# Row maxima of the first attention over 1024 columns at once, on a pair of PSUM banks, in place of two halves on alternating banks

### Which function is being tuned?

```python
x = x + L0_xattn(layernorm(x), ctx)      # the block that the change touches
x = x + L0_ffn(layernorm(x))             # 8 experts of rank 16
x = x + L1_xattn(layernorm(x), ctx)      # 32 heads of width 128, 4 kv heads
x = x + L1_ffn(layernorm(x))             # 64 experts of rank 8

def L0_xattn(hidden, enc):
    x = rmsnorm(hidden, ln_w)
    q = einsum('bqd,hd->bqh', x, wq)     # 32 heads
    k = einsum('bkd,hd->bkh', enc, wk)   # 8 heads, each used by 4 query heads
    v = einsum('bkd,hd->bkh', enc, wv)
    scores = einsum('bhqd,bhkd->bhqk', q, k) / sqrt(32)
    attn = softmax(scores)               # over 1024 context rows
    return einsum('bqh,dh->bqd', einsum('bhqk,bhkd->bhqd', attn, v), wo)
```

### What was edited?

An item is now all 1024 columns of a query tile: two products, into bank 0 and bank 1, and one reduction over both banks. There are 16 items in a group in place of 32. One item stands at the beginning of each slot, before the scores; in the query projection one stands behind every second chunk of three products. `item0` counts by `NI0`, and `mx0_done` starts at 1 in place of 2.

```diff
--- before.py
+++ after.py
@@ -81,7 +81,7 @@
 KVL = 8 * 16
 LAG0, LAG1 = 4, 2
 RP0, RE0 = 4, 2
-NI0 = 2 * GT
+NI0 = GT
 NDV = 35
 
 
@@ -138,7 +138,7 @@
         mr = sb("mr", [P, TT, 14], F32)
         ex0 = sb("ex0", [P, TT, E0], F32)
         comb = sb("comb", [P, TT, E0], F32)
-        half0 = sb("half0", [P, R0, TT, 2], F32)
+        half0 = sb("half0", [P, R0, TT, 1], F32)
         nm0 = sb("nm0", [P, R0 * TT, 2], F32)
         nmp = sb("nmp", [P, 2 * R0, TT], F32R)
         sum0 = sb("sum0", [P, R0 * T // P], F32)
@@ -330,7 +330,7 @@
 
         def item_bank(g, k):
 
-            return SB0 + (g * NI0 + k) % 2
+            return slice(SB0, SB0 + 2)
 
         def split0(g, j, u):
 
@@ -353,22 +353,12 @@
 
         def ahead0(g, i):
 
-            if i < 10:
-                q, first, second, third = g + 1, [2 * i + 12], [2 * i + 13], []
-            elif i == 10:
-                return [], [], [(g + 2, 0)] if g + 2 < KV0 else []
-            else:
-                q = g + 2
-                first, second, third = [([], [1], [2]), ([3], [4], [5]), ([6], [7], []), ([8], [9], []), ([10], [11], [])][i - 11]
-            return [[(q, k) for k in ks] if q < KV0 else [] for ks in (first, second, third)]
+            q, k = (g + 1, i + 6) if i < 10 else (g + 2, i - 10)
+            return [[(q, k)] if q < KV0 else [], [], []]
 
         def early0(n):
 
-            if n < 2 * GT:
-                return [(0, n)]
-            if n == 2 * GT + 3:
-                return [(1, 0)]
-            return [(1, n - 2 * GT - 4)] if n > 2 * GT + 4 else []
+            return [divmod(n // 2, GT)] if n % 2 == 0 and n // 2 < GT + 6 else []
 
         def sum0_count(b, g, j):
 
@@ -829,16 +819,18 @@
 
                 def max_scores0(g, k):
 
-                    j, t, half = k // (2 * TT), k // 2 % TT, k % 2
-                    if t == 0 and half == 0:
+                    j, t = divmod(k, TT)
+                    if t == 0:
                         pe.wait_ge(q_packed[g % 2][j], b * (KV0 // 2 * 48) + (g // 2 + 1) * 48)
                         if j == 0:
                             pe.wait_ge(k_packed[g % 2], b * (KV0 // 2 * 48) + (g // 2 + 1) * 48)
                             if g == 0:
                                 wait_acc(A_Q0 + 2)
                     pe.wait_ge(mx0_done, item0(b, g, k) + 1)
-                    pe.matmul(ps[:, item_bank(g, k), :], qp[0:NK0, g % 2, j, :].rearrange("p (n t) -> p t n", t=TT)[:, t, :],
-                              kp[0:NK0, g % 3, half * 512:(half + 1) * 512], start=True, stop=True).then_inc(s0_ready, 1)
+                    for half in range(2):
+                        mm = pe.matmul(ps[:, SB0 + half, :], qp[0:NK0, g % 2, j, :].rearrange("p (n t) -> p t n", t=TT)[:, t, :],
+                                       kp[0:NK0, g % 3, half * 512:(half + 1) * 512], start=True, stop=True)
+                    mm.then_inc(s0_ready, 1)
 
                 def stream0(items):
 
@@ -1506,7 +1498,7 @@
             v.sem_inc(acc_evac, 1)
             v.sem_inc(act_done, 1)
             v.sem_inc(qt_lo, 1)
-            v.sem_inc(mx0_done, 2)
+            v.sem_inc(mx0_done, 1)
             v.sem_inc(o0_free, H0 + 2)
             for i in range(2):
                 v.memset(wrp[i][:, :, :].bitcast(F32), 0.0).then_inc(dve_c, 1)
@@ -1606,13 +1598,13 @@
                 xt_split(0)
                 def max0(g, k):
 
-                    j, t, half = k // (2 * TT), k // 2 % TT, k % 2
-                    v.wait_ge(s0_ready, b * (2 * NT0) + (g * 2 * GT + k + 1))
-                    v.tensor_reduce(half0[:, j, t, half:half + 1], ps[:, item_bank(g, k), :], X, ALU.max).then_inc(mx0_done, 1)
+                    j, t = divmod(k, TT)
+                    v.wait_ge(s0_ready, item0(b, g, k) + 1)
+                    v.tensor_reduce(half0[:, j, t, :], ps[:, item_bank(g, k), :].rearrange("p a n -> p (a n)"), X, ALU.max).then_inc(mx0_done, 1)
 
                 def join_max0(g):
 
-                    v.wait_ge(mx0_done, item0(b, g, 2 * GT) + 2)
+                    v.wait_ge(mx0_done, item0(b, g, NI0) + 1)
                     v.sem_inc(dve_steps, 1)
                     halves = half0[:, :, :, :].rearrange("p j t a -> p (j t) a")
                     high = nmp[:, 0:R0, :].rearrange("p j t -> p (j t)")
@@ -1631,7 +1623,7 @@
 
                     for g, k in items:
                         max0(g, k)
-                        if k == 2 * GT - 1:
+                        if k == NI0 - 1:
                             join_max0(g)
 
                 for g in range(KV0):
```

### Where does the old version spend its time?

The page is one execution under the profiler, slowest core; times in us unless marked ns, Lnnn a source line. Parts: engine busy times, 40 slices in busy tenths (PEclk is TensorE's granted clock), DMA queues, the critical chain, the costliest instruction groups (busy, mean ns, idle before and its releaser), DMA issues.

```text
span 3587.2 us, 42797 instructions
## 1 busy us (share of the span) xinstructions
PE 3488.3 (97%) x16544; PEld 2786.8 (78%) x16544; DVE 1820.9 (51%) x2476; ACT 1732.0 (48%) x2399; POOL 1243.9 (35%) x648
## 2 busy tenths in 40 slices
PE   7999999999999999999889999999999999999998
PEld 6777677788888888887677776777888888888876
DVE  4777232355355455454457773224554544544544
ACT  3488622455355455454225885224554544544542
POOL 4688743201201201201356897432022022021022
PEclk9999999999999999999999999999999999999999
DMA  4211233311212212201252113343121121121112
GB/s 155 68 40 41 95 115 130 120 36 52 72 30 65 62 27 68 59 21 33 76 174 59 47 30 107 115 147 100 27 74 54 27 75 53 27 80 48 22 44 71
DMA packets 220795, 246.17 MB, mean 69 GB/s; under 512 B 46417, under 2 KB 154961, under 8 KB 220561
## 3 DMA queue, kind: packets, MB, share of 16 engines
q1 hardware_dynamic: 220592, 243.44, 23.0%
HBM read 197.64 MB, written 33.16 MB: 64 GB/s over the span
## 4 chain that ended last, share of the span: by engine, by line
PE 90%; DVE 5%; ACT 2%; DMA 1%; POOL 1%; issue 1%; SPq 0%; DVEq 0%; ACTq 0%
PE ps L751 22%; PE ps L753 22%; PE ps L752 22%; PE ps L881 9%; PE ps L916 3%; PE ps L840 3%; PE ps L892 3%; PE ps L914 2%; PE ps L913 2%; DVE stats L1544 1%; ACT e L1306 1%; PE ps L815 1%; DVE x L1588 1%; DVE act L1555 1%; DVE half L1611 1%
## 5 line engine op out<-in xcount | busy, mean ns | idle before, releaser
L1150 ACT ACTIVATE ph<-ps 128x512 fp32r<-128x512 f32 x768 | 460.0, 599 | 756.5 <-PE ps L881 756.4
L1380 POOL TENSOR_TENSOR gl<-graw,gh 128x1024 fp32r<-128x1024 f32 (+1 forms) x204 | 421.5, 2066 | 761.3 <-ACT gh L1150 761.1
L1536 DVE TENSOR_TENSOR pl<-ps,ph 128x512 fp32r<-128x512 f32 x768 | 511.7, 685 | 325.3 <-ACT ph L1150 323.9
L1380 POOL TENSOR_TENSOR qwl<-qraw,qwh 128x1024 fp32r<-128x1024 f32 x64 | 154.0, 2406 | 1427.6 <-ACT qwh L1150 1427.6
L1753 DVE TENSOR_REDUCE nmax<-ps 128x1 f32<-128x1536 f32 x256 | 450.0, 1758 | 386.9 <-PE ps L753 386.7
L1150 ACT ACTIVATE gh<-graw 128x1024 fp32r<-128x1024 f32 (+1 forms) x204 | 188.4, 924 | 694.1 <-PE ps L753 673.9
L881 PEld LDWEIGHTS ps<-ident,e 128*128 128x128 f32 x3072 | 381.8, 141 | 101.7 <-issue 1.8
L881 PE MATMUL ps<-ident,e 128*128 128x128 f32 x3072 | 458.6, 272 | 0.9 <-ACT e L1306 0.9
L1380 POOL TENSOR_TENSOR pl<-e,ph 128x1024 fp32r<-128x1024 f32 x184 | 437.0, 2390 | 64.5 <-ACT ph L1225 64.5
L1306 ACT ACTIVATE e<-ps,nmax 128x1536 f32<-128x1536 f32 x256 | 394.2, 1540 | 115.5 <-DVE nmax L1753 115.5
L1611 DVE TENSOR_REDUCE half<-ps 128x1 f32<-128x512 f32 x512 | 348.2, 690 | 137.9 <-PE ps L840 131.9
(11 more groups left out here) (184 smaller groups left out, 6454.6 us busy)
## 6 DMA issues: line engine op xcount, KB each, us to landing
graw<-in_wo_dram SPq DMA_DIRECT2D x80, 512.0 KB, 3.3
qraw<-in_wq_dram SPq DMA_DIRECT2D x64, 512.0 KB, 5.1
craw<-in_ctxT_dram SPq DMA_DIRECT2D x32, 512.0 KB, 3.6
rb<-inv1s SPq DMA_DIRECT2D x64, 256.0 KB, 4.2
graw<-in_w_kv_dram SPq DMA_DIRECT2D x48, 256.0 KB, 2.7
graw<-in_wq_dram SPq DMA_DIRECT2D x16, 512.0 KB, 4.3
qp<-qh SPq DMA_DIRECT2D x128, 64.0 KB, 2.0
graw<-in_wbase_dram SPq DMA_DIRECT2D x16, 512.0 KB, 3.3
```

What stands on the lines that cost most here:

```text
L1150: return sc.activation(o, i, ACT.Copy, scale=scale)
L1380: return po.tensor_tensor(o, i, h.bitcast(F32), ALU.subtract)
L1536: return v.tensor_tensor(o, i, h.bitcast(F32), ALU.subtract)
```

### How fast was the old version?

| what | value |
|---|---|
| time, median of 3 | 3588.65 us |
| the profiled execution: its time, its span | 3588.93 us, 3587.2 us |
| PE busy | 3488.3 us, 97% of the span |
| DVE busy | 1820.9 us, 51% |
| ACT busy | 1732.0 us, 48% |
| POOL busy | 1243.9 us, 35% |
| chain that ended last | PE 90%, DVE 5%, ACT 2% |
| reductions of halves, line 1611 | 512, 348.2 us busy, mean 690 ns |
| granted TensorE clock, mean | 0.992 |

### What did the forecast say?

The prediction took TensorE to bound the kernel where the change acts. It added 31 us in the slots, 12 in the query projection and 4 for joining reductions and output additions: +47 us, giving 3635 us, range 3610 to 3652.

### What happened to the run time?

The kernel now needs 1.9% more time.

The kernel after takes 3654.82 us (median of four runs, 3653.42 to 3656.2) against 3588.15 us before (four runs as well): a ratio of 1.0187, 95% interval 1.0175 to 1.0199, 66.7 us slower. The range ended at 3652.

What follows compares the result with a forecast made beforehand.

Steps and rivals of the forecast that it cites:

- The loop: Split slots: reduction 1.225, release 0.04, products 0.62 and 0.235, next start 0.04; sum 2.16 us, 0.28 longer than the slot.
- the long slots hide it: One slot in four, with four long value products, stays at 2.66 us despite the 2.16 us from pair to pair.
- the sum over slots: Group of 16 slots: 12 x 2.16 + 4 x 2.66 = 36.56 us, 2.34 more; 6.6 groups, two batches: +31 us.
- 12 in the query projection: Query projection, a pair after every six products: 22 pairs x 0.28 x 2 = +12 us.
- The slot with the joining reductions: One slot per group: small reductions joining the maxima, and adding of outputs, add about 0.3 us x 14 = +4 us.
- The way to the other side: Weight load and queue hide more, 1.88 us suffices, only stops go: 3575 us; faster by over 0.3%: chance 0.05.
- the 1.0 us of stops that was named: Each group of 16 slots: about 1 us to save, two stops in which a product waited for a maximum.
- The gain on VectorE: Reductions for the maxima: 1024 columns at 1.225 us against 1.40 for two halves; VectorE is not the limit.

### Why the direction was right and the time too low

**The main cause.** The kernel became 66.7 us slower because the two banks of the maxima are now filled, reduced and released as one. Pair of products, reduction over 1024 columns and release make a loop with no overlap in it, and TensorE, which sets the pace of this stage, has only 1.87 us of work from one pair to the next in a split slot (eight products, four of them short value products); such a slot takes 2.18 us. Two runs show it from two sides. With the two products in the place where the change puts them, but each half reduced and released on its own bank, the kernel took 3594.45 us. With the change as it is, but the reduction cut to 512 columns (the other half left out), it took 3578.96 us, and with 768 columns 3599.74 us: the loss is there only where the loop is longer than the slot. What is left for the place of the pair is about 7 us, as the first of these runs has a ratio of 1.0020 to the kernel before (1.0011 to 1.0030, so 4 to 11 us).

**The loop was forecast, and nearly to size.** From a reduction of 1.225 us interpolated between two shapes, 0.62 us from the restart of a product to its end, 0.235 for the second and two releases of 0.04, the forecast made 2.16 us; most split slots take 2.18. The interpolated reduction measured 1.224. The 0.62 contains some 0.40 us in which the product runs to its end, which is nearly twice the 0.235 us from one product to the next in a row: a loop pays it, a stream does not. The ends of products are modelled in the profile, but starts on both sides say the same: from the load of weights at 304.76 us to the start of the next reduction at 305.66 us are 0.90 us, and 0.62 + 0.235 + 0.04 make 0.895. The Trainium skill (TensorE: Matmul & The Clock Gate, Single matmul latency) gives a latency of about (398 + N) / 2.4 ns for a single bf16 product of N columns at full clock, from which 379 ns is an estimate for 512 columns. The rows here have 387 to 400 ns for one product of 512 columns at full clock, on operands of another type, 2 to 6% above it.

**That the long slots hide it** held: a slot with the four long value products still takes 2.65 us.

**The step that failed is the sum over slots, which charged the steady loop everywhere; four of its terms were too small.** The forecast was 3635 us, at most 3652; the kernel took 3654.82. The sum behind it made +47 us, of which 35 in the slots and 12 in the query projection; the traces show 48.7 and 14.8, and 3.3 elsewhere. The 13.7 us that the slots are short of lie in the first group of the two batches (11.3 us measured, 5.3 charged), in the ten middle groups (33.5 measured, 26.4 charged) and, with 0.5 us, in the last ones.

1. The opening slots. The forecast charged these slots as if they had their value products. The first four of each batch have only the pair and the scores, so the loop has just four products to hide behind. In the second batch they took 7.14 us before and 10.26 us after, 3.1 more, where the forecast charged some 0.8. Four loops of 2.18 us would make 8.7; the other 1.5 us are an estimate of what the clock of point 2 adds in them.
2. The clock, in the same place, which the forecast put at nothing. After the change TensorE stood idle 1.41 us ahead of the first pair there (1.38 before the change) and 0.84 us ahead of the second, and from about then its granted clock was at the lower level, 1.2 GHz, for some 13 us in each batch:

```profile
142.50:156.00 13.50, 11.62 (x25) 7.58 (x26) 5.92 (x6) 8.37 (x9) 9.13 (x5) 0.50 0.11 32
1963.00:1975.50 12.50, 11.02 (x24) 6.92 (x24) 6.07 (x5) 7.39 (x8) 8.90 (x4) 0.50 0.06 16
```

   These rows are of the kernel after: the stretch, its length, busy us and instructions of PE, PEld, DVE, ACT and POOL, granted clock, DMA share, GB/s. Two further profiled executions of the same kernel show the lower level in this place as well, in both batches. The one trace of the kernel before has it in the first batch only, and shorter; in the second its clock stayed at the full level:

```profile
143.00:150.50 7.50, 6.94 (x18) 5.14 (x19) 2.44 (x5) 5.30 (x6) 5.76 (x4) 0.56 0.11 25
1922.00:1930.00 8.00, 6.31 (x19) 4.34 (x20) 6.13 (x9) 6.31 (x7) 7.28 (x4) 1.00 0.25 66
```

   At the lower level the loop takes 2.56 us and not 2.18, and the first slot of eight products 3.4 us. With 1. this makes the first group 4.0 us longer in the first batch and 7.3 in the second. That the longer stops bring the lower level is not shown. The kernel before stopped alike in both batches (1.38, 0.17 and 1.29 to 1.31 us) and had it in one. With the two products in the place of the change but the halves on alternating banks, TensorE had no other stop there than that of 1.41 us, which ended at 136.99 us, and its clock still fell in the first batch (the same columns as above):

```profile
137.00:140.00 3.00, 2.92 (x7) 1.99 (x8) 2.13 (x4) 1.80 (x3) 2.38 (x1) 0.80 0.46 131
140.00:144.00 4.00, 4.00 (x11) 2.77 (x9) 3.00 (x5) 3.40 (x5) 3.63 (x2) 0.50 0.00 0
```

3. The slot with the joining reductions, the four small ones that make the maxima of a group ready. It takes 2.76 us, 0.58 more than the loop; 0.3 was charged. The four small reductions, the addition of outputs and the next reduction follow one another from 316.27 to 318.95 us in the profiled execution, and all of it is inside the loop.
4. A release that comes later. Where an addition of outputs or the first of the joining reductions follows right behind the reduction, the slot takes 2.23 us and not 2.18. There are four such slots in a group. Together with 3., and with a loop of 2.18 us and not 2.16 in the other slots, a middle group became 3.3 us longer and not 2.6, in ten groups 7 us.

The query projection fits the same loop: it has 22 pairs in a batch with six products between, and grew by 7.4 us where 22 x 0.28 = 6.2 were forecast, so 0.34 us a pair. Most pairs there are 2.18 us apart; one distance is 2.62 us, where the joining reductions of the first group fall, which the forecast did not charge.

**The way to the other side** was that the loop might fit into 1.88 us, as the load of weights and the queue would hide more, with 3575 us as its time. It does not fit at 1024 columns. Where it does, since the reduction covers only 512, a middle group lost the 1.0 us of stops that was named (34.2 to 33.2 us), and the kernel took 3578.96 us, 8 us less than before where 14 were named.

**The gain on VectorE was worth less than it looked.** The forecast set 1.225 us against 1.40 for two halves. Two halves in a row measured 1.29 us, so one long reduction saves 0.06 us against them, and 0.14 us against the halves of the kernel before, which ran only in part right behind each other (34.9 us over 256 items), on an engine that does not set the pace. A row of the kernel before already had the 1.29 us:

```profile
305.21 1.29 DVE L1611 TENSOR_REDUCE half<-ps 128x1 f32<-128x512 f32 x2
```

### What carries over to other kernels?

When a change makes one item out of two alternating buffers, write the loop of one item down (fill to its end, release, drain, release) and set it against the work that the limiting engine has between two fills; as long as the loop is shorter than that work, the drain may grow at no cost; once it is longer, each tenth of a microsecond of drain is paid in full in every slot. Do this for the thinnest stretch of the pipeline too, where it fills, and for the slot in which the draining engine has other work, not only for the steady slot. A faster drain does not pay for a lost buffer: here the long reduction won 0.06 us an item against two halves in a row, and with two halves in both cases, starting and releasing the two banks together took 4.0 us more in a group of 16 slots than one at a time.

### What did the runs show of the hardware that was not expected?

- Two reductions of 512 columns behind each other take 1.29 us in all, though one alone takes 0.69: the second adds only 0.60.
- A reduction's release reached TensorE later, in the places looked at, when another VectorE instruction stood right behind it. In the kernel after, the load of weights starts 0.05 us after a reduction's end (304.71 to 304.76) and 0.11 us after it when the addition of outputs follows (306.89 to 307.00; the reduction is the one from 305.66, of 1.23 us). With two halves released together it is the same: 0.05 (304.35 to 304.40) and 0.12 (302.05 to 302.17). Why was not tested.

```profile
306.92 0.69 DVE L1661 TENSOR_TENSOR act<-ps,qraw 32x512 f32<-32x512 f32 x1
307.00 0.54 PEld L831 LDWEIGHTS ps<-kp,qp 96*128 96x128 f32 x2 [0.44 <-issue]
```

- In the thin stretch at the beginning of the slots, where TensorE stood idle at most 1.41 us at a time, the granted clock went to 1.2 GHz for some 13 us, in both batches. With the reduction over 512 columns, where the stops behind the first are 0.3 to 0.4 us long, it stayed at the full level through the same slots (1.00 from 137 to 150 us). Which stops matter is open: with the halves on alternating banks in the same place the clock fell too, in the first batch, with no stop behind the first.
- The 3.3 us outside the stretches of the table were not traced to a cause: each of the two long stretches that the change does not touch became 2.9 us longer, and the stretch ahead of the first product of the maxima 2.4 us shorter.
